# A language-model tower on one core: the first attention written out unit by unit, with splits taken from the projection's bank and paired maxima products

### Which function is being tuned?

```python
q, k, v = split(x @ qkv_w.T + qkv_b)          # 12 heads of 64
scores = einsum('bhnd,bhmd->bhnm', q, k) / sqrt(64)
attn = softmax(scores, axis=-1)               # over 1024 keys
out = einsum('bhnm,bhmd->bhnd', attn, v)
out = out @ proj_w.T + proj_b
```

### Which lines change?

- The loop over pairs of heads is gone: all 24 units are written out, so that waits are on constants.
- ScalarE writes the high part straight from the projection's bank, with the bias, in two halves; VectorE writes the low part from the same bank in two halves. The tile TQ, VectorE's cast and the scaled bias go. The score's scale moves into the exponential. A bank with a projection is free again when the low part is made.
- The low part of the keys, not of the queries, now lies in the second half of the k tile; q holds the high part of the queries twice. The lower rows of q2 and k2 hold the low queries and the high keys.
- B products read 64 rows each: one half of the key columns from the upper 64 rows, the other from the lower. They wait for all six transfers.
- M turns the column of maxima itself, in fp32r, with an output of one row. The bf16 split of the maxima on VectorE goes.
- Projections move from the slots 0 and 1 to 3 and 4, M from after slot 7 to the slots 6 and 7, the first B tile from slot 2 to slot 1, and the four reciprocals spread over the slots.

```diff
-        BSLOT = [0, 0, 1, 2, 1, 2, 2, 0]
+        BSLOT = [0, 1, 1, 1, 1, 2, 2, 0]
+        UNITS = 2 * H
+        def slot_tiles1(u, i):
+            t = [("C", u, i, 0), ("C", u, i, 1)]
+            if i in (3, 4) and u + 2 < UNITS:
+                t += [("A", u + 2, i - 3)]
+            if i in (6, 7) and u + 1 < UNITS:
+                t += [("M", u + 1, i - 6)]
+            if i == 1 and u > 0:
+                t += [("D", u - 1)]
+            return t
...
# SyncE: the transfers
-                for dst, src, sem_ in [(q_of(k)[0:D1], HH[0:D1], mb), (q_of(k)[D1:P], LL[0:D1], mb),
-                                       (k_of(k)[0:D1], HH[D1:P], mb), (k_of(k)[D1:P], HH[D1:P], mb),
-                                       (q2_of(k)[0:D1], HH[0:D1], mc), (k2_of(k)[0:D1], LL[D1:P], mc)]:
+                for dst, src, sem_ in [(q_of(u)[0:D1], high[0:D1], mb), (q_of(u)[D1:P], high[0:D1], mb),
+                                       (k_of(u)[0:D1], high[D1:P], mb), (k_of(u)[D1:P], low[D1:P], mb),
+                                       (q2_of(u)[D1:P], low[0:D1], mc), (k2_of(u)[D1:P], high[D1:P], mc)]:
...
+                sp.wait_ge(rot_ready, tile1[("C", u, KB - 1, 1)] + 1)
+                if u + 2 < UNITS:
+                    move(u + 2)
...
# ScalarE
-                nc.scalar.activation(TQ[:, HALF * hh:HALF * hh + HALF], rotT[k % NROT], ACT.Identity,
-                                     scale=qks[:, 0:1], bias=qkbs[:, hcol:hcol + 1]).then_inc(rot_done, 1)
+                nc.scalar.activation(split_of(u)[0][:, HALF * x:HALF * x + HALF], bank1(("A", u, x)), ACT.Identity,
+                                     bias=bias_of(u)).then_inc(hh_done, 1)
...
# VectorE
-                nc.vector.tensor_copy(HH[:, :], TQ[:, :]).then_inc(hh_done, 1)
-                dve.wait_ge(hh_done, u + 1)
-                nc.vector.tensor_tensor(LL[:, :], TQ[:, :], HH[:, :].bitcast(F32), ALU.subtract).then_inc(ll_done, 1)
+                nc.vector.scalar_tensor_tensor(out=low[:, cols], in0=bank1(("A", u, x)), scalar=bias_of(u),
+                                               in1=high[:, cols].bitcast(F32), op0=ALU.add, op1=ALU.subtract)\
+                    .then_inc(ll_done, 1)
...
-                nc.vector.tensor_copy(MZ[:, k % 2, :, MROW], MC[:, k % 2, :]).then_inc(mz_hi, 1)
-                dve.wait_ge(mz_hi, u + 1)
-                nc.vector.tensor_tensor(MZ[:, k % 2, :, MROW + 1], MC[:, k % 2, :], MZ[:, k % 2, :, MROW], ALU.subtract)\
-                    .then_inc(mz_ready, 1)
...
# TensorE
-                    mm = pe.matmul(rotT[k % NROT][:, P * i:P * i + P], MZ[:, j % 2, 4 * hh + i, :], identB[:, :],
-                                   start=True, stop=True)
+                pe.wait_ge(rowmax, KB * u + 4 * x + 4)
+                    mm = pe.matmul(bank1(("M", u, x))[0:1, P * i:P * i + P], MC[:, u % 2, 4 * x + i:4 * x + i + 1],
+                                   identR[:, :], start=True, stop=True)
...
+                if i == 0:
+                    pe.wait_ge(moved_b[u % 2], 64 * (u // 2 + 1))
+                    pe.wait_ge(moved_c[u % 2], 32 * (u // 2 + 1))
                 for hh in range(2):
-                    mm = pe.matmul(scoreB[i % 2][:, hh, :], q[:, P * i:P * i + P], k_[:, HALF * hh:HALF * hh + HALF],
-                                   start=True, stop=True)
+                    r = slice(D1 * hh, D1 * hh + D1)
+                    mm = pe.matmul(scoreB[i % 2][:, hh, :], q_of(u)[r, P * i:P * i + P],
+                                   (k_of, k2_of)[hh](u)[r, HALF * hh:HALF * hh + HALF], start=True, stop=True)
```

More of the change, by code:

```diff
@@ L39 @@
 MROW = 96
-KC = MROW + 2
 CONV_ROWS = 99
@@ L133, in prob2, with bias_of, split_of @@
             return PA[:, at * S:(at + 1) * S]
+        def bias_of(u):
+            return qkb[:, u // 4 % 2, u % 2:u % 2 + 1]
+        def split_of(u):
+            if u == 1:
+                return [PA[:, (2 + i) * S:(3 + i) * S].bitcast(F32R) for i in range(2)]
+            return HH[:, :], LL[:, :]
         def prob(i):
@@ L280, in wait_normed @@
                 eng.wait_ge(norm_act, 2 * (len(done) - of_token))
-        BSLOT = [0, 0, 1, 2, 1, 2, 2, 0]
[L289 to L305, removed]
-            return t
@@ new lines, in tower, with bank1, ll_number @@
+        order1 = [("A", u, x) for u in range(2) for x in range(2)] + [("M", 0, x) for x in range(2)] + \
+            [t for u in range(UNITS) for i in range(KB) for t in slot_tiles1(u, i)] + [("D", UNITS - 1)]
+        tile1 = {t: n for n, t in enumerate(order1)}
+        act_freed1 = [sum(t[0] != "A" for t in order1[:n + 1]) for n in range(len(order1))]
+        R1, E1 = len(order1), act_freed1[-1]
+        def bank1(t):
+            return rotT[tile1[t] % NROT]
+        def ll_number(u, x):
+            return 2 * u + x + 1
@@ L349, in tower @@
         tile2 = {t: n for n, t in enumerate(order2)}
-        act_freed = [R1 + sum(t[0] != "A" for t in order2[:n + 1]) for n in range(len(order2))]
+        act_freed = [E1 + sum(t[0] != "A" for t in order2[:n + 1]) for n in range(len(order2))]
         def a_number(q, m):
@@ L399, in _ @@
             sp.wait_ge(v_ready, 2 * TB)
-            move(1, 2)
+            move(1)
             for i in range(4):
                 sp.wait_ge(v_stored[i], 64)
[L404 to L428, removed]
+            for u in range(UNITS):
+                p, j = u // 4, u % 4
+                if j == 0 and p + 1 < PAIRS:
+                    sp.wait_ge(wl_done, p + 1)
+                    sp.dma_start(WRAW[:, :, :, :].rearrange("p a b c -> p (a b c)"), a["w1"][p + 1]).then_inc(raw1, 16)
+                    sp.dma_start(qkb[:, (p + 1) % 2, :], a["qkb"][p + 1]).then_inc(raw1, 16)
+                sp.wait_ge(rot_ready, tile1[("C", u, KB - 1, 1)] + 1)
+                if u + 2 < UNITS:
+                    move(u + 2)
+                if j == 0:
+                    load_v(1, p)
+                elif j == 2 and p + 1 < PAIRS:
+                    load_v(0, p + 1)
             wait_normed(sp, 1, 3, 3)
@@ L500, in blank @@
             def blank(i):
[L501 to L504, removed]
+                nc.gpsimd.memset(q2_of(i)[0:D1].bitcast(F32), 0.0).then_inc(consts, 1)
+                nc.gpsimd.memset(k2_of(i)[0:D1].bitcast(F32), 0.0).then_inc(consts, 1)
+                pool.wait_ge(consts, 3 * i + 3)
+                nc.gpsimd.memset(k2_of(i)[0:1].bitcast(F32), 1.0).then_inc(consts, 1)
             blank(0)
-            pool.wait_ge(consts, 5)
+            pool.wait_ge(consts, 4)
             def twice(stage, j, g):
@@ L537, in _ @@
             blank(1)
-            pool.wait_ge(consts, 8)
+            pool.wait_ge(consts, 7)
             pool.sem_inc(psum_step, NP)
[L541 to L556, removed]
+            for u in range(UNITS):
+                for i in range(1, KB):
+                    pool.wait_ge(rot_done, act_freed1[tile1[("C", u, i, 1)]])
+                    if i == 1:
+                        if u >= 2:
+                            pool.wait_ge(rot_ready, tile1[("D", u - 2)] + 1)
+                        nc.gpsimd.tensor_tensor(psum_of(u), prob(0), prob(1), ALU.add).then_inc(psum_step, 1)
+                    else:
+                        pool.wait_ge(psum_step, NP + 7 * u + i - 1)
+                        nc.gpsimd.tensor_tensor(psum_of(u), prob(i), psum_of(u), ALU.add).then_inc(psum_step, 1)
             wait_normed(pool, 1, 2, 0)
@@ L685, in _, with take, high_half @@
[L685 to L689, removed]
+            def take(t):
+                act.wait_ge(rot_ready, tile1[t] + 1)
+            def high_half(u, x):
+                take(("A", u, x))
+                if u >= 2 and x == 0:
+                    act.wait_ge(moved_b[(u - 1) % 2], 64 * ((u - 1) // 2 + 1))
+                    act.wait_ge(moved_c[(u - 1) % 2], 32 * ((u - 1) // 2 + 1))
+                nc.scalar.activation(split_of(u)[0][:, HALF * x:HALF * x + HALF], bank1(("A", u, x)), ACT.Identity,
+                                     bias=bias_of(u)).then_inc(hh_done, 1)
@@ L690, in _, with m_copy @@
+            def m_copy(u, x):
+                take(("M", u, x))
+                nc.scalar.activation(q2_of(u)[0:1, HALF * x:HALF * x + HALF], bank1(("M", u, x))[0:1, :], ACT.Copy)\
+                    .then_inc(rot_done, 1)
+            for u in range(2):
+                for x in range(2):
+                    high_half(u, x)
             v_blocks(2)
             v_blocks(3)
[L692 to L714, removed]
-                            nc.scalar.activation(DEN[:, :], rotT[k % NROT], ACT.Copy).then_inc(rot_done, 1)
-                        elif kind == "A":
-                            if x == 0:
-                                act.wait_ge(ll_done, u + 2)
-                            t_half(k, x, j % 2, n)
-                        elif kind == "M":
-                            m_tile(k, q2_of(j + 1), x, n)
@@ L723, in copy_o @@
+            for x in range(2):
+                m_copy(0, x)
             def copy_o(u):
```

(262 more changed lines are left out.)

107 lines of the change are left out of this document (22 added, 85 removed).

### What did one profiled run look like?

How to read it: one execution, slowest core, us unless ns; L and a number is a source line. 1 busy time by engine, 2 the same in 40 slices (tenths; PEclk the granted TensorE clock), 3 DMA queues, 4 the chain that set the end, 5 groups by cost and what they waited for, 6 DMA issues and landing times.

```text
span 1438.5 us, 16650 instructions
## 1 busy us (share of the span) xinstructions
PE 1196.2 (83%) x5532; PEld 666.8 (46%) x5532; DVE 915.8 (64%) x1096; ACT 671.1 (47%) x1215; POOL 504.6 (35%) x270
## 2 busy tenths in 40 slices
PE   2648898898989889989999867888888889657899
PEld 1645444444444444444444754333333333116788
DVE  5545778877777878777875747677777777116100
ACT  2423444444435444434444352666777667422333
POOL 2124656647655756655667060000000000001500
PEclk8688999999989999999999966999999999557899
DMA  3243422332224213312330000000000000110000
GB/s 111 69 126 91 99 63 52 77 75 61 58 48 105 58 44 83 85 44 58 71 77 0 1 17 0 1 8 5 4 5 5 5 6 10 62 48 3 20 12 14
DMA packets 33979, 64.15 MB, mean 45 GB/s; under 512 B 5290, under 2 KB 20093, under 8 KB 33693
## 3 DMA queue, kind: packets, MB, share of 16 engines
q1 hardware_dynamic: 21376, 57.08, 15.7%
q10 hardware_dynamic: 12544, 6.29, 1.5%
HBM read 16.03 MB, written 9.58 MB: 18 GB/s over the span
## 4 chain that ended last, share of the span: by engine, by line
PE 60%; DVE 22%; issue 9%; ACT 3%; DMA 3%; SPq 1%; DVEq 0%; POOL 0%; ACTq 0%; POOLq 0%
PE PS L1412 9%; PE PS L1264 8%; PE PS L1223 6%; PE PS L1378 5%; DVE MC L949 5%; PE PS L1208 5%; PE PS L1421 4%; PE PS L1528 4%; PE PS L1306 4%; DVE MZ L955 4%; PE PS L1307 4%; DVE LL L1071 3%; PE PS L1493 2%; PE PS L1351 2%; DVE QK L1061 2%
## 5 line engine op out<-in xcount | busy, mean ns | idle before, releaser
L552 POOL TENSOR_TENSOR PA<-PA 128x1024 f32<-128x1024 f32 x144 | 362.3, 2516 | 91.6 <-ACT PA L708 87.0
L708 ACT ACTIVATE PA<-PS 128x512 f32<-128x512 f32 x384 | 208.8, 594 | 289.3 <-PE PS L1307 285.9
L1071 DVE TENSOR_REDUCE LL<-PS 128x1 fp32r<-128x1024 f32 x192 | 231.6, 1222 | 98.0 <-PE PS L1404 98.0
L949 DVE TENSOR_REDUCE MC<-PS 128x1 f32<-128x1024 f32 x192 | 226.3, 1217 | 99.3 <-PE PS L1223 98.9
L763 ACT ACTIVATE PA<-PS 128x512 f32<-128x512 f32 x384 | 202.4, 600 | 89.6 <-PE PS L1412 89.0
L1264 PE MATMUL PS<-PA,V 128*64 128x512 f32 x768 | 212.8, 634 | 0.0
L1412 PE MATMUL PS<-QK 64*128 64x512 f32 x384 | 156.2, 490 | 44.5 <-DVE QK L1061 41.5
L1306 PE MATMUL PS<-QK 128*128 128x512 f32 x384 | 159.5, 415 | 2.1 <-ACT QK L681 2.1
L1404 PE MATMUL PS<-QK 64*128 64x512 f32 x384 | 154.9, 479 | 6.4 <-DVE LL L1071 5.9
L1223 PE MATMUL PS<-QK 128*128 128x512 f32 x380 | 123.4, 436 | 41.8 <-DVE MC L949 41.8
L1307 PE MATMUL PS<-QK 98*128 98x512 f32 x384 | 156.7, 408 | 0.0
(11 more groups left out here) (173 smaller groups left out, 1581.3 us busy)
## 6 DMA issues: line engine op xcount, KB each, us to landing
QK<-HH SPq DMA_DIRECT2D x96, 256.0 KB, 4.8
QK<-LL SPq DMA_DIRECT2D x48, 256.0 KB, 4.6
VD<-BIG ACTq DMA_DIRECT2D x16, 384.0 KB, 3.0
V<-VD SPq DMA_DIRECT2D x12, 512.0 KB, 4.9
OD<-BIG SPq DMA_DIRECT2D x48, 34.0 KB
WRAW<-in_w SPq DMA_DIRECT2D x6, 256.0 KB, 3.8
out<-HT SPq DMA_DIRECT2D x16, 96.0 KB, 1.6
WP<-in_wp SPq DMA_DIRECT2D x1, 1152.0 KB, 7.3
```

Of the source, the lines that this page charges most:

```text
L552: nc.gpsimd.tensor_tensor(psum_of(j), prob(i), psum_of(j), ALU.add).then_inc(psum_step, 1)
L708: nc.scalar.activation(prob(i)[:, HALF * x:HALF * x + HALF], rotT[k % NROT], ACT.Exp)\
L949: nc.vector.tensor_reduce(MC[:, k % 2, i:i + 1], scoreB[i % 2], AX.XY, ALU.max, negate=True)\
L1071: nc.vector.tensor_reduce(MZ2[:, i, at:at + 1], scoreB[head], AX.XY, ALU.max, negate=True).then_inc(rowmax, 1)
```

### How long did it take before?

| | |
|---|---|
| time before, median of 3 | 1439.37 us (1436.96 to 1440.01) |
| the profiled execution, its own time | 1440.32 us |
| its span | 1438.5 us |
| TensorE matmul (PE) busy | 1196.2 us, 83% |
| VectorE (DVE) busy | 915.8 us, 64% |
| ScalarE (ACT) busy | 671.1 us, 47% |
| GpSimd (POOL) busy | 504.6 us, 35% |
| TensorE in the stretch 130 to 755 us, most of the first attention | 561.87 of 625 us busy, granted clock 0.97 |
| chain that ended last | PE 60%, DVE 22%, issue 9% |

### What happened to the run time?

The edit cost 6.2% of the run time.

The changed kernel takes 1526.46 us (1518.54 to 1538.27, 4 runs) against 1438.16 us before (1433.92 to 1440.01, 4 runs): 1.0625 times as long, 95% interval 1.0547 to 1.0703. It is slower, as forecast, but by 88 us instead of 20, and outside the range.

A forecast was written before the change was run, and what follows sets the result against it. TensorE in program order was taken to set the pace: 3.7 us per unit won, 5.3 us lost standing, 0.6 us given back; +22 us over 22 units, less a few at the start, gives 1458 us, range 1412 to 1485.

The forecast's parts named there:

- The stand on the transfers: First attention, ahead of each unit's first maxima product: TensorE waits 5.3 us per unit for six transfers of queries and keys.
- just hidden: Before the change, the transfers landed 9.0 us after the last score product, the first maxima product came 9.4 us after.
- this stand costs only its own length: TensorE's wait for the transfers entered the forecast as 5.3 us per unit, with no further term for the clock.
- The waits on VectorE: TensorE's waits in each unit: 1.8 us at the third row-maximum product, 0.5 us at the maxima's cast, 0.6 us at weight splits, saved.
- Two halves side by side: Row-maximum pairs, 0.74 us one after the other, get 0.25 us shorter: 2 us saved in eight pairs.
- The turn of the maxima: Turning the maxima in fp32r on TensorE costs about 0.6 us more per unit.
- the net: Per unit of the first attention: +1.6 us, less some 0.6 us from weight-split waits; +22 us over 22 units.
- The way to the other side: Transfers land some 3 us sooner, the stand shrinks to 2 us, time about 1395 us; chance of faster 0.30.

### Why the prediction found the direction and missed the size

**The main cause.** The change asks for the next unit's queries and keys too soon. Their six transfers start when the last score product of the old unit has ended. By the traces' semaphore events the last of them is there 9.3 us later, before (606.82 less 597.48 us) and after the change (609.12 less 599.86 us) alike. Before, TensorE had work for 9.4 us ahead of the first maxima product: projections, denominators and two slots. It waited there for the first four transfers only, which had come at 604.31 us. The change took the projections out of the gap, put the first maxima product one slot earlier, behind only 3.4 us of work, and made it wait for all six. TensorE then stands 6.0 us in each unit (137.6 us over 23 units), and by the trace's clock records runs 3 to 6 us of the work behind that at the lower clock level. With the first two maxima products moved back by one slot, and nothing else, the changed kernel took 1425.3 us, with the first ones two slots later 1364.0 us, and in the change's own slots but with a wait for four transfers only 1485.2 us, against 1526.5 us as changed and 1439 us before. So with the maxima products in their former slots the change as a whole wins 0.9% (0.9911), and with a place later than either kernel had it wins 5% (0.950, interval 0.9445 to 0.9563). The kernel before was not run with that later place, so how much of the 5% the other parts of the change bring by themselves stays open.

**The stand on the transfers, said to be 5.3 us per unit.** Right in kind, 0.7 us too small: 5.98 us in the traced unit. The last transfer was there after 9.3 us instead of 9.0, and the work in the gap was 3.4 us instead of 3.7, because only one of the two turns of the maxima, 0.32 us, lies in it. That the transfers had been "just hidden" before held for the last two alone; the four that the maxima product waited for then were there 2.6 us ahead of it.

**That this stand costs only its own length: the step that failed.** The prediction had no term for TensorE's clock. The same 2299 matmuls took 590.4 us at a mean granted clock of 0.89 in the changed kernel, and 540.4 us at 0.99 with the first maxima products two slots later. Of these 50 us some 9 come from the maxima products, of which two always follow each other there (0.66 us, against 2 x 0.43 us alone); the other 41 us, an estimate, are the clock, 1.8 us per unit. The kernel before paid a part of this already: by the clock records 36 us of TensorE's work ran at the lower level before, 101 us after the change, and 7 us with the maxima products two slots later. At 41 us for the 94 us between the last two, the change added about 28 us, 1.2 us per unit. That is the largest single part of what the forecast missed. The trace before had shown such a price: behind a wait of 1.79 us a pair of maxima products took 1.20 us, where it took 0.74 us elsewhere in the same unit. It came behind 7 of the 21 waits of that kind, and the granted clock behind the others was 1.00. The price of a wait should have been taken from wait and aftermath together.

**The waits on VectorE, said to give back 1.8 + 0.5 + 0.6 us per unit.** Right in kind, a little less in size. All idle time of TensorE in the units was 62.5 us before, and 60.3 us of it were of this kind; after the change 8.1 us are left for the maxima, and none for the splits. That is 2.3 us per unit of the 2.9.

**Two halves side by side, said to give 2 us per unit.** Too much; the 0.25 us per pair stood on no row. In the change's own order, by the starts of the products, a pair alone takes 0.43 us instead of 0.58 and two in a row 0.66 instead of 1.03, so that the eight pairs of a unit take 3.0 us instead of 4.2, 1.2 us less. Set one after the other again (with the first maxima products two slots later), TensorE was busy 1.3 us longer per unit and a unit took 0.9 us longer.

**The turn of the maxima, said to cost 0.6 us more.** Right in sign, too large; this figure too stood on no row. From its start to the start of the next product each of the two turns takes 0.32 us (599.70 to 600.02 us), 0.64 us in all, against 0.43 us for both before (599.02 to 599.45 us): 0.2 us more.

**The sum.** From the first to the last unit's output the kernel takes 729.4 us instead of 644.7 us, 84.7 us more: idle time of TensorE went from 62.5 to 139.0 us, 76.5 us more, its busy time from 582.2 to 590.4 us, 8.2 us more. The forecast put the net at +1.0 us per unit; it is +3.7 us. Of the 2.7 us between them, by estimates from the rows above, 1.2 us are the clock, about 0.8 us the pairs in the change's own order, 0.6 us the waits that gave back less and 0.4 us the stand (130.5 us of it lie in this stretch, 5.7 us per unit); the cheaper turn takes 0.4 us off. That comes to 2.6 us.

**The way to the other side, that six transfers at once land 3 us sooner.** They don't: the last came after 9.3 us, not 6. With only four to wait for, the stand fell from 6.0 to 3.6 us: each further transfer of 256 KB adds about 1.2 us.

Not tried: an earlier start of the transfers with a third set of operand tiles. What the lower clock costs was read from two kernels with different stands, not from one with the stand alone taken away.

### What carries over to other kernels?

When a change moves a consumer of a transfer, or takes work out from between the transfer's start and that consumer, count the work left in the gap against the time from start to landing, in us, before anything else. A transfer that was "just hidden" is hidden only by the work that happened to lie there. A stand of TensorE of several us that comes back in every round is dearer than its length, since the products behind it can run at the lower clock: here 6.0 us of standing came with some 1.8 us more. The Trainium skill, "DMA: Bandwidth & Descriptors", in its rules for kernel authors, says to issue a transfer early and wait on its semaphore late; here this holds with 6.0, 2.4 and 0.7 us of standing at three places of the same wait.

### What did the runs show of the hardware that was not expected?

**TensorE's clock.** All 22 stands between the units of the kernel as changed (5.8 to 6.2 us) and all 22 of the one that waits for four transfers (3.4 to 5.0 us) had the lower clock in or behind them: in the traced units 5.98 and 3.49 us with 0.54 and 0.51 in the next 6 us. In the kernel with the maxima products back in their former slots the stands are 1.6 to 4.0 us, most of them about 2.5 us. Behind 6 of the 22 the granted clock of the next 6 us was 0.50 to 0.72, behind the other 16 it was 1.00. Two of nearly the same length, 2.54 and 2.57 us, came out differently (the rows below: the first stand and the 6 us behind it, then the 6 us behind the second). So at this length the stand alone doesn't tell whether the clock falls; what else decides it, no run here isolates. For the time of a unit it meant that shortening the stand from 6.0 to 3.6 us saved only 1.69 us, and from 6.0 to 2.4 us 4.4 us.

```profile
592.18:594.72 2.54, 0.01 (x1) 0.03 (x1) 0.00 (x0) 0.60 (x1) 1.32 (x1) 1.00 0.98 242
594.72:600.72 6.00, 6.00 (x27) 3.16 (x27) 4.54 (x4) 2.56 (x5) 3.21 (x2) 1.00 0.07 26
317.77:323.77 6.00, 6.00 (x15) 2.46 (x16) 2.70 (x3) 1.19 (x2) 2.36 (x1) 0.50 0.06 22
```

**VectorE beside GpSimd.** VectorE's output products take 2079 ns in the mean after the change and 837 ns before, with the same operands from the same memories. The trace after shows two of them (VectorE, first fence) lying over two sums of GpSimd (second fence); before, in the unit traced, the two took 1.66 us from 600.80 us, and GpSimd was done at 601.19 us.

```profile
599.02 4.91 DVE L943 TENSOR_TENSOR BIG<-ORAW,REC 64x512 f32<-64x512 f32 x2
```

```profile
598.21 5.16 POOL L528 TENSOR_TENSOR PA<-PA 128x1024 f32<-128x1024 f32 x2 [1.09 <-ACT PA L686]
```

The Trainium skill, "SBUF — State Buffer", in the section on its two separate sides, says that VectorE with two operands in SBUF and GpSimd share one pair of ports, held by one of them for a whole instruction. These times agree with it: VectorE's pair ends at 603.93 us, 0.6 us after GpSimd's second sum. No run separated the two engines here, so it stays an explanation. In the changed kernel this costs no time that shows, since TensorE stands at that place anyway; with the first maxima products two slots later, waits of 12.4 us in all appear ahead of the value products. There ScalarE's copy of a unit's output, which the next value products wait for, itself waits 29.2 us in all for VectorE's output products.
